# Deformable sampling by 32x32 tiles of x and of its row differences, with positions spread from 24 rows

## What was changed

The layout of phases 2 to 4 turns: xd stays in SBUF with 32 channels of each of four quarters of the image (32 rows each) on the 128 partitions, and pixels lie along the free dimension. A window is four rows in each of the four quarters; a unit is a strip of 28 columns of it (16 in the last strip), 8 x 5 = 40 units. x is turned in 32x32 blocks by VectorE, GpSimd takes the differences between neighbouring rows, and these blocks are the stationary operands (32x32) of matmuls whose moving operand is a hat in x, and that hat times max(dy, 0) or min(dy, 0). So the weighting in y happens before the matmul, and the sum over rows in PSUM. The offsets go through a small table in memory and come back as 24 rows (quarters x 3 bfloat16 parts x 2), from which one matmul spreads the positions of 9 taps, two rows and a strip. The samples are then convolved with the tap weights (K = 128: rows x channels), x is added, and the 64 output channels are projected in phase 2 window by window, with bn_stats for the last group norm. Phase 4 only normalises, adds and stores. The padded copy of xd in memory and the z products, grams and per-row reductions are gone; phase 1 loads and prepares fewer tables, and the fallback phase 3 follows the new layout.

```diff
-                        for k in range(TAPS):
...
-                            mm = nc.tensor.matmul(ps_u[:, i % 2, k // SPLITAT, n * K * IC:(n + 1) * K * IC], hats[:, g % 2, k, r, :],
-                                                  z[:, t % 2, k, i + ky:i + ky + K, :].rearrange("p r o -> p (r o)"), start=True, stop=True)
+WROWS = 4
+WINDOWS = QROWS // WROWS
+STRIP = 28
+STRIPS = -(-W // STRIP)
+UNITS = WINDOWS * STRIPS
...
+                def load_rows(w):
+
+                    sp.wait_ge(parts_ready, w + 1)
+                    at_least(sp, py_filled, 2 * STRIPS * (w - 1))
+                    for g in range(QUARTERS):
+                        sp.dma_start(table[w, g, :, :, :].rearrange("s m x -> m s x"), parts[IC * g:IC * g + 2 * TAPS, :, :]).then_inc(rows_stored, 16)
+                    sp.wait_ge(rows_stored, 16 * QUARTERS * (w + 1))
+                    sp.dma_start(rows[0:ROWS_USED, w % 2, :, :].rearrange("p k x -> p (k x)"),
+                                 table[w, :, :, :, :].rearrange("g s (n k) x -> (g s n) (k x)", n=2)).then_inc(rows_loaded[w % 2], 16)
...
+                def distance(u, half):
...
+                    act.wait_ge(px_filled, q + 1)
+                    at_least(act, hat_made, q - 1)
+                    nc.scalar.activation(dist[:, half, 0:n], ps_px[:, 0:n], ACT.Abs, bias=neg[:, 0:1]).then_inc(dist_made, 1)
+
+                def hat(u, half):
...
+                    at_least(act, fill_made, PAIRS * (u - 1))
+                    nc.scalar.activation(hats[:, u % 2, 0, half * n:(half + 1) * n], dist[:, half, 0:n], ACT.Relu, bias=one[:, 0:1], scale=-1.0).then_inc(hat_made, 1)
+
+                def evict(u, pair):
...
+                    nc.scalar.activation(samples[:, 2 * pair:2 * pair + 2, :, first:first + p],
+                                         ps_s[:, 2 * pair:2 * pair + 2, 0:WROWS * K * p].rearrange("p g (m x) -> p g m x", x=p), ACT.Copy).then_inc(evicted, 1)
...
+                for u in range(UNITS):
+                    w, i = divmod(u, STRIPS)
+                    for pair in range(PAIRS):
+                        evict(u, pair)
+                        if u + 2 < UNITS:
+                            distance(u + 2, pair)
+                    if u + 2 < UNITS:
+                        for half in range(2):
+                            hat(u + 2, half)
...
+                def offsets(w):
...
+                    for kx in range(K):
+                        for g in range(QUARTERS):
+                            mm = nc.tensor.matmul(ps_side[IC * g:IC * g + IC, :], woff[:, kx, :], shifted[:, w % 2, g, :, kx + 1:kx + 1 + W], start=(kx == 0), stop=(kx == K - 1))
+                    mm.then_inc(side_filled, 1)
+
+                def positions(u, xy, half):
...
+                        at_least(pe, dist_made, q)
+                        nc.tensor.matmul(ps_px[:, 0:TAPS * 2 * WIDTH[t]], sel[0:ROWS_USED, 0, :], pixels, start=True, stop=True).then_inc(px_filled, 1)
...
+                        at_least(pe, tilt_made, 2 * (q - 1))
+                        nc.tensor.matmul(ps_py[:, half, 0:TAPS * 2 * WIDTH[t]], sel[0:ROWS_USED, 1, :], pixels, start=True, stop=True).then_inc(py_filled, 1)
+
+                def fill(u, pair):
+
+                    w, t = strip_of(u)
+                    p = K * WIDTH[t]
+                    if pair == 0:
+                        pe.wait_ge(diff_made, w + 2)
+                        pe.wait_ge(tilt_made, 4 * (u + 1))
+                    at_least(pe, evicted, PAIRS * (u - 1) + pair + 1)
+                    taps = [hats[:, u % 2, n, 0:WROWS * K * p].rearrange("p (m x) -> p m x", x=p) for n in range(K)]
+                    for n in range(K):
+                        for r in (0, 1, 2, -1, 4, 3):
+                            lo, hi = max(r - 1, 0), min(r + 1, WROWS - 1)
+                            row = WROWS * w + SIDE + r - (n == 2)
+                            part = slice(0, IC) if n == 0 else slice(IC, 2 * IC)
+                            j = r % WROWS
+                            for g in (2 * pair, 2 * pair + 1):
+                                own = slice(IC * g, IC * g + IC)
+                                mm = nc.tensor.matmul(ps_s[IC * j:IC * j + IC, g, lo * p:(hi + 1) * p], xt[own, row // WROWS % SLOTS, row % WROWS, t, part],
+                                                      taps[n][own, 2 * lo + r + 1:2 * hi + r + 2:2, :], start=(n == 0 and -1 <= r < WROWS - 1), stop=(n == K - 1), skip_group_check=True)
+                    mm.then_inc(fill_made, 1)
+
+                def convolve(w):
...
+                    for r in range(WROWS):
+                        for kx in range(K):
+                            for g in range(QUARTERS):
+                                mm = nc.tensor.matmul(ps_side[IC * g:IC * g + IC, r * W:(r + 1) * W], wrot[:, r, kx, :], samples[:, g, K * r + kx, first:first + W],
+                                                      start=(kx == 0), stop=(kx == K - 1))
...
+                def project(w, n):
+                    pe.wait_ge(side_drained, side_number("h", w, n) - 1)
+                    for h in range(HALVES):
+                        mm = nc.tensor.matmul(ps_side[OWN * h:OWN * h + OWN, :], w3z[:, HALVES * h + n, :], o2[:, :], start=True, stop=True)
+                    mm.then_inc(side_filled, 1)
...
+                for u in range(UNITS):
+                    w, i = divmod(u, STRIPS)
+                    if u == 0:
+                        pe.wait_ge(cleared, QUARTERS)
+                    for pair in range(PAIRS):
+                        fill(u, pair)
+                        if u + 2 < UNITS:
+                            positions(u + 2, 0, pair)
+                    if u + 2 < UNITS:
+                        for half in range(2):
+                            positions(u + 2, 1, half)
+                    if w and i == 0:
+                        convolve(w - 1)
+                    elif w and i in (1, 2):
+                        project(w - 1, i - 1)
+                    elif i == 3 and w + 2 <= LAST:
+                        offsets(w + 2)
...
+                def tilts(u):
+                    n = TAPS * 2 * WIDTH[strip_of(u)[1]]
+                    for half in range(2):
...
+                        for m, towards in ((1, ALU.max), (2, ALU.min)):
+                            nc.vector.scalar_tensor_tensor(hats[:, u % 2, m, own], ps_py[:, half, 0:n], 0.0, hats[:, u % 2, 0, own], towards, ALU.mult).then_inc(tilt_made, 1)
```

More of the change, by code:

```diff
@@ L110, in affine, with phase1 @@
     V.tensor_scalar(col(9), col(5), -1.0, beta, ALU.mult, ALU.add).then_inc(ready, 1)
-def phase1(nc, a, patch, xdp, xst, gn, first, last):
+def phase1(nc, a, patch, xd, gn, gntop, rows, sel, neg, one, last):
     with ExitStack() as ctx:
@@ L259, in _ @@
                     sp.dma_start(xr[:, j, :, :], a["x"][:, :, s * STEP:(s + 1) * STEP].rearrange("b c n -> c b n")).then_inc(x_loaded[j], 16)
[L262 to L269, removed]
+                w3z, same, g3, b3, posc, woff, wrot, last_loaded = last
@@ L299, in _ @@
[L299 to L313, removed]
+                for ones_of in (ones[:, :], go[:, 0:1], one[:, :]):
+                    nc.gpsimd.memset(ones_of, 1.0).then_inc(cleared, 1)
@@ L712, in _, with phase2 @@
                 nc.vector.tensor_copy(gn[:, :], ps_a).then_inc(gn_ready, 1)
[L714 to L731, removed]
+                nc.vector.tensor_scalar(gntop[:, :], ps_a, topmask[:, 0:1], None, ALU.mult).then_inc(gn_ready, 1)
+                for h in range(2):
+                    dve.wait_ge(shift_made, h + 1)
+                    part_of = patch[:, h * BANK:(h + 1) * BANK]
+                    nc.vector.scalar_tensor_tensor(part_of, ps_y2[:, h, :], chosen[:, C:C + 1], part_of, ALU.add, ALU.add).then_inc(patch_ready, 1)
+def phase2(nc, a, patch, xd, table, rows, sel, neg, one, last, hh, hstat, flag, shared, xres, res_loaded):
     with ExitStack() as ctx:
@@ L740, in phase2 @@
         sem = lambda n: ctx.enter_context(nc.semaphore(n))
-        ON_POOL = (0, 3, 6)
-        ON_DVE = tuple(k for k in range(TAPS) if k not in ON_POOL)
-        ident, identb, sel, wzq, woff, zeros, parts, o2, shifted, dist, xq = first
-        firstxs = dist[:, :, :].rearrange("p n (r w) -> p (n r) w", w=W)
-        z = sb("z", [W, 2, TAPS, ZROWS, IC])
-        offs = sb("offs", [W, 2, ROWS, OFFS])
-        rest = sb("rest", [W, 2, ROWS, TAPS])
-        pxrows = sb("pxrows", [SELK, 2, ROWS, W], BF16)
@@ L858, in side_number @@
-        def side_number(t, use):
-            return SIDE_ORDER.index((t, use)) + 1
-        def offsets_pass(t, half):
-            return half if t == -1 else t + 2
+        w3z, _, _, _, posc, woff, wrot, last_loaded = last
+        LAST_LOADS = 8
+        shifted = shared[0:K * IC, :].rearrange("p (n g r w) -> p n g r w", n=2, g=QUARTERS, r=WROWS)
+        late = shared[:, 0:(SEGS - EARLY_SEGS) * WPIX]
+        SLOTS = 3
+        xt = sb("xt", [C, SLOTS, WROWS, STRIPS, 2 * IC])
```

(172 more changed lines are left out.)

769 lines of the change are left out of this document (207 added, 562 removed).

## What the kernel has to compute

```
# layer 0: only the last 32x32 patch of each image changes: x1 = x with that patch attended, up to 4 times,
#          until an F test over the batch stops it
y   = conv1x1(x1, w1)                       # 128 -> 32 channels
xd  = relu(group_norm(y, g1, b1))           # 32 x 128 x 128 for an image
off = conv3x3(xd, w_off)                    # 18 channels: dy, dx for each of 9 taps
py, px = gy + ky + dy, gx + kx + dx         # for each tap k = (ky, kx)
sampled[c, k, y, x] = bilinear(xd[c], py, px)      # zero outside the image
out = einsum('bckhw,ock->bohw', sampled, w_def) + xd
return relu(group_norm(conv1x1(out, w3), g3, b3)) + x1
```

## The kernel as it stood

| | |
|---|---|
| median time of 3 runs | 788.44 us |
| span of the profiled execution, slowest core | 779.7 us (cores 746.4 to 779.7) |
| mean granted TensorE clock, fastest and slowest core | 0.899, 0.855 to 0.856 |
| PE busy | 680.0 us (87%), 5157 matmul instructions, as many weight loads |
| DVE busy | 550.3 us (71%) |
| ACT busy | 349.3 us (45%) |
| POOL busy | 255.7 us (33%) |
| matmuls of hats and z (L1160) | 2304 instructions, 387.6 us |
| position matmuls (L1113) | 288 instructions, 121.1 us |
| sums over taps on VectorE (L1217) | 128 instructions, 208.2 us |
| last projection (L1519) | 128 instructions, 16.2 us |

### One profiled run, no edit

How to read it: one execution, slowest core, us unless ns; L and a number is a source line. 1 busy time by engine, 2 the same in 40 slices (tenths; PEclk the granted TensorE clock), 3 DMA queues, 4 the chain that set the end, 5 groups by cost and what they waited for, 6 DMA issues and landing times. The chain is left out here.

```text
span 779.7 us, 13488 instructions; the slowest of 8 cores (746.4 to 779.7 us)
## 1 busy us (share of the span) xinstructions
PE 680.0 (87%) x5157; PEld 498.1 (64%) x5157; DVE 550.3 (71%) x920; ACT 349.3 (45%) x791; POOL 255.7 (33%) x188
## 2 busy tenths in 40 slices
PE   1796986479999999999999999999999999949745
PEld 0342542247778768877877878777877887737723
DVE  0364574661633747899799798889889889937924
ACT  1231232163533345566567456556566556513214
POOL 5000120001221344455555344455355434332100
PEclk9988898695555558999999988999999999956959
DMA  8969898026406000200228031041031000000027
GB/s 254 317 212 292 236 326 216 0 54 140 76 2 104 1 0 1 52 1 15 39 47 183 14 66 28 1 79 21 14 71 22 1 1 3 0 1 0 2 57 223
DMA packets 45300, 61.79 MB, mean 79 GB/s; under 512 B 5107, under 2 KB 34995, under 8 KB 44720
## 3 DMA queue, kind: packets, MB, share of 16 engines
q1 hardware_dynamic: 44576, 59.98, 30.4%
q10 hardware_dynamic: 432, 0.37, 0.2%
q0 software_dynamic: 224, 0.54, 0.2%
HBM read 53.27 MB, written 6.46 MB: 77 GB/s over the span
## 5 line engine op out<-in xcount | busy, mean ns | idle before, releaser
L1160 PE MATMUL ps_u<-z,hats 128*128 128x96 f32 x2304 | 387.6, 307 | 0.8 <-DVE prod L1252 0.8
L1160 PEld LDWEIGHTS ps_u<-z,hats 128*128 128x128 f32 x2304 | 334.5, 214 | 74.2 <-issue 74.2
L949 POOL TENSOR_SCALAR hats<-dist 128x512 f32<-128x512 f32 x93 | 183.5, 1973 | 269.9 <-ACT dist L1025 180.6
L1025 ACT ACTIVATE dist<-ps_px 128x512 f32<-128x512 f32 x288 | 170.1, 596 | 116.0 <-PE ps_px L1113 112.1
L1217 DVE TENSOR_REDUCE conv<-prod 128x32 f32<-128x864 f32 x128 | 208.2, 1628 | 0.0
L1252 DVE TENSOR_TENSOR prod<-ps_u,hy 128x480 f32<-128x480 f32 (+1 forms) x256 | 142.8, 598 | 25.8 <-PE ps_u L1160 24.8
L1209 DVE TENSOR_SCALAR hats<-dist 128x512 f32<-128x512 f32 x195 | 91.3, 492 | 85.0 <-ACT dist L1025 84.9
L1113 PE MATMUL ps_px<-pxrows,sel 29*128 29x512 bf16 x288 | 121.1, 420 | 13.7 <-issue 10.8
L990 ACT ACTIVATE z<-ps_z 128x288 f32<-128x288 f32 x126 | 51.6, 410 | 59.4 <-PE ps_z L1073 59.3
L1113 PEld LDWEIGHTS ps_px<-pxrows,sel 29*128 29x128 bf16 x288 | 26.4, 92 | 47.1 <-issue 23.4
L1073 PE MATMUL ps_z<-wzq,xq 128*128 128x288 f32 x126 | 54.2, 430 | 0.2 <-ACT z L990 0.2
(11 more groups left out here) (249 smaller groups left out, 542.5 us busy)
## 6 DMA issues: line engine op xcount, KB each, us to landing
xr<-in_x SPq DMA_DIRECT2D x16, 1920.0 KB, 12.8
shifted<-xd_padded SPq DMA_DIRECT2D x21, 320.0 KB, 5.3
xs<-xd_padded SPq DMA_DIRECT2D x64, 64.0 KB, 2.1
out<-y SPq DMA_DIRECT2D x16, 256.0 KB, 4.0
xres<-xd_padded SPq DMA_DIRECT2D x12, 256.0 KB, 8.1
xres<-in_xown SPq DMA_DIRECT2D x2, 1536.0 KB, 13.7
xd_padded<-xres SPq DMA_DIRECT2D x4, 520.0 KB, 7.3
others<-in_patches SPq DMA_DIRECT2D x1, 1536.0 KB, 14.3
```

What stands on the lines that cost most here:

```text
L949: in_turn(nc.gpsimd.tensor_scalar(hats[:, group % 2, k, :, :].rearrange("p r w -> p (r w)"), dist[:, (TAPS * group + k) % DISTS, :], 1.0, ...
L1025: nc.scalar.activation(dist[:, q % DISTS, :], ps_px[:, q % 2, :], ACT.Abs).then_inc(px_drained, 1)
L1160: mm = nc.tensor.matmul(ps_u[:, i % 2, k // SPLITAT, n * K * IC:(n + 1) * K * IC], hats[:, g % 2, k, r, :], z[:, t % 2, k, i + ky:i + ky + ...
```

## On the chip

The kernel now needs 36.1% less time.

The kernel takes 502.46 us (median of 4 runs, 497.81 to 504.95), against 789.85 us before on the same chip (784.58 to 803.94): a ratio of 0.6391, 95% interval 0.631 to 0.6471. The forecast of 485 us, 430 to 575 us, holds it.

A forecast was written before the change was run, and what follows sets the result against it. The prediction took PE to bound the sampling before and after. Phase 1 165 us, start 25, eight windows 232, tail 10, last phase 28 and span-to-time 9 gave 469 us; half-clock stretches made it 485 us, between 430 and 575 us.

The forecast's parts named there:

- That TensorE bounds the sampling before: In the sampling, about 165 to 740 us, PE is busy almost without a gap, at half clock for the first 120 us.
- That the shape of the matmuls was the cost before: In the sampling, every row and tap makes a 128x128 fp32 hat the stationary operand for only 96 columns.
- That eight tiles overlap, 1.5 us a pair of quarters, 1.8 us with gaps: In the new sampling matmuls, a pair takes 1.5 us if eight tiles overlap; a unit 3.0 us, 3.6 with gaps.
- That ScalarE and VectorE would not bound it after: In the new sampling, ScalarE needs some 3.7 us a unit and VectorE some 2.6 us, so PE stays the bound.
- The sum, 469 us and 16 us more for stretches at half clock: Whole kernel: 165 + 25 + 232 + 10 + 28 + 9 = 469 us; some stretches at half clock make it 485 us.
- Eight windows of 29 us, 232 us: Sampling: 4.6 full units a window, 22 us, plus 7 us for convolution, offsets and projection; eight windows make 232 us.
- The small terms: Outside the windows: phase 1 165 us, start 25 us, tail 10 us, last phase 28 us, between span and time 9 us.
- The way to the other side: Sampling tiles do not overlap, PE runs short of instructions: unit 13 us, kernel near 810 us; slower by over 1% 0.03.

## Afterwards

### Why the prediction was right, and where its terms were off

The kernel fell from 789.85 us to 502.46 us, and the main cause is TensorE's time in the sampling: this stretch took 570 us with TensorE busy for 96% of it, and takes 284 us with 97%; in cycles, 490 us at the full clock (570 x 0.86) became 213 us (284 x 0.75). Most of that is the sampling matmuls, 387.6 us busy before and 156.5 us after. Position matmuls that fell from 121.1 to 65.6 us and the 54.2 us of matmuls for z are part of it too, against 37.5 us for the new convolution; no run took these parts from one another.

- **That TensorE bounds the sampling before.** Right, with VectorE closer than was said. Four rows took 15.4 us at the full clock and 31 us at half. With VectorE's reduction of each row cut to a third, which took 126 us of its work away, the kernel took 762.8 us in place of about 783 us, so these 126 us were worth some 20 us. The change removes all 208 us of reductions; the last 82 us were not cut by themselves, but TensorE already had no gap (40.00 of 40 us busy, twice) with the first 126 us gone.
- **That the shape of the matmuls was the cost before.** Right. A 128x128 fp32 block of hats was stationary for 96 columns only. With 32 columns in place of 96, twelve instructions took the same 2.41 us at half clock: the loads set the rate there, and the change replaces them by loads of 32x32 blocks of x, with the hats moving. At the full clock an instruction took 106 ns before and one of the tiles 23 ns after; that the loads set the 106 ns too is likely and not shown.
- **That eight tiles overlap, 1.5 us a pair of quarters, 1.8 us with gaps.** Tiles do overlap, and the sum came out near, but by two errors that cancel. The 72 instructions took 1.63 us at the full clock. With the same matmuls in an order that gives four tiles at a time, the pair took 2.33 us, and the kernel 668.6 us. The prediction's price was 1 ns per column and instruction of a tile, taken from matmuls of four column tiles in phase 1; four tiles at a time needed 2.33 us for 3024 such columns, 0.77 ns each. And eight tiles were to take half the time of four; they were 1.43 times as fast (2.33 / 1.63). Too high a price and too full an overlap gave 1.5 us between them, and that is luck.
- **That ScalarE and VectorE would not bound it after.** Right. With VectorE's products cut to 18 columns, half of its busy time in the sampling, the kernel took 503.3 us. ScalarE was busy for 148 of the 284 us; its work was not cut.
- **The sum, 469 us and 16 us more for stretches at half clock.** The failing term is the clock. Eight windows of 29 us, 232 us, was 19 us too much for the cycles of the stretch: 213 us at the full clock, which is under 27 us a window, and that holds some 5 us of the tail too. But the granted clock was 0.75 on average in the stretch, which adds 71 us (284 - 213), where 16 us were allowed. The allowance means a clock of 0.94 (232 / 248), more than the 0.86 that even the kernel before had in its sampling.
- **The small terms.** Phase 1 ended at 152 us and not at 165 us, the start took 31 us and not 25 us (the first matmul of the tiles is at 182.9 us), what follows the last convolution 35 us (466 to 501) where 38 us was said for tail and last phase, and the median lay 1.4 us over the span and not 9 us. Together they are some 18 us less than forecast, and with the 19 us of the windows they hid most of the 55 us miss on the clock. That 502 us lies so near 485 us is in part this luck.
- **The way to the other side**, tiles that do not overlap and an engine short of instructions, did not come: the matmuls of the tiles were preceded by 0.9 us of idle time in all.

What is not settled is why the clock falls within a window of the new kernel. It was at 0.50 from 260 to 264 us and at 1.00 from 268 us on, with TensorE busy for the whole of both stretches. No run varied the clock without changing TensorE's work.

### What to carry to other kernels

Where a matmul's stationary operand is full and made anew for few columns, turn it round: make the small reused operand stationary, in tiles, and let the large fresh one move; then order the matmuls so that all tiles take turns (here by alternating between two quarters of the image, which lie on different rows of the array), since order alone was worth a quarter of the time here, though most of that came through the clock. Price TensorE's work in cycles and take the clock as a term of its own: a cut in TensorE's work can lower the granted clock, and what it gives back can be more than the cut. Before crediting a gain to work that went, cut that work alone in the kernel before: here 126 us of VectorE's were worth 20 us.

### What the runs showed of the hardware that was not expected

Three edits to TensorE's work, two of which cut it, lowered its clock. The kernel before had a granted clock of 1.00 for most of its sampling. With the moving operand cut from 96 to 32 columns and nothing else changed, the granted clock was 0.50, 1.2 GHz, for the whole sampling, though the profile shows TensorE busy for 40.00 of 40 us with weight loads in 32.89 of them, and the kernel took 1055.7 us. With the hats and z in fp32r, half as many instructions, it was 0.50 for the whole sampling too, and the kernel took 825.3 us. In the new kernel, the order with four tiles at a time lowered it from 0.75 to 0.55.

The Trainium skill, "TensorE: Matmul & The Clock Gate", Part 1, says that the gate is set by how busy the engine has been recently. By that rule an engine busy without a gap would have had its full clock in all these runs; the measured 0.50 at 40.00 of 40 us decides: here the busy share of the profile did not tell the clock.
